# First phase in a new order: normalisations, casts and Relu on ScalarE, C rows in two banks, x loaded first

## What was changed

All of it is in the first phase. ScalarE does both layer norms as `rstd*x + shift`, where VectorE forms the negated mean and GpSimd multiplies it by `rstd`; ScalarE also does the three casts of the split and a Relu with bias in place of VectorE's add and maximum. The step size is then one add of 128x1024. The C row gets a second bank and is made a state ahead; the output projection gives up its own bank and uses `pr[1]`, later in the group. Each stage of the preparation moves: statistics two groups ahead, transposes at state 0, convolutions at 2 and 3, Silu at 4, 5 and 7, softplus at 11. The second layer norm of a group is spread over the next two groups. At the start, x is loaded first and the weights have three semaphores in place of one.

```diff
+        c_ps = [m.ps(f"c_ps{i}") for i in range(2)]
+        po = pr[1]
...
+                sp.dma_start(xt[:, 0, :, :], xv[0]).then_inc(x_in[0], 16)
+                sp.dma_start(ident[:, :], w["ident"]).then_inc(id_in, 16)
+                sp.dma_start(in_w[:, :], w["L0_attn_in_proj_w"]).then_inc(conv_in, 16)
...
                 def pre_rstd(g):
                     pool.wait_ge(var_ready, g + 1)
+                    at_least(pool, xn_ready, g)
+                    nc.gpsimd.tensor_tensor(rstd[:, :], ve[:, :], mhalf[:, :], ALU.pow).then_inc(in_rstd, 1)
+                    pool.wait_ge(in_rstd, g + 1)
+                    nc.gpsimd.tensor_tensor(shift_in[:, :], nmean[:, :], rstd[:, :], ALU.mult).then_inc(rstd_ready, 1)
...
                     n = g * NS + s
-                    at_least(pe, prod_rd, n)
-                    pe.matmul(c_ps[:, :], sel[:, NS + s, :], bc[p][:, :], start=True, stop=True).then_inc(cc_mm, 1)
+                    at_least(pe, prod_rd, n - 1)
+                    pe.matmul(c_ps[s % 2][:, :], sel[:, NS + s, :], bc[p][:, :], start=True, stop=True).then_inc(cc_mm, 1)
...
                 def out_proj(g):
                     pe.wait_ge(yg_rd, g + 1)
-                    at_least(pe, on_rd, g)
+                    pe.wait_ge(pos_rd, min(g + 3, NG))
...
+                def pre_norm(g):
+                    act.wait_ge(rstd_ready, g + 1)
+                    at_least(act, xT_ps, g)
+                    for c in range(NCH):
+                        last = nc.scalar.activation(xn[:, c, :], xt[:, g, c, :], ACT.Identity,
+                                                    bias=shift_in[:, c:c + 1], scale=rstd[:, c:c + 1])
+                    last.then_inc(xn_ready, 1)
...
+                def bc_mid(g, p):
+
+                    act.wait_ge(rest_rd, g + 1)
+                    nc.scalar.copy(mid[64:96, :], rest[64:96, :]).then_inc(mid_rd, 1)
+                    nc.scalar.copy(bc[p][32:64, :], rest[32:64, :])
...
+                    at_least(act, dt_rd, 2 * g)
+                    for h in range(H):
+                        last = nc.scalar.activation(above[:, h, :], pr[h][:, :], ACT.Relu, bias=dt_b[:, h:h + 1])
+                    last.then_inc(pos_rd, 1)
...
-                    pre_own.mark(dve.tensor_scalar(flat, pr[h][:, :], dt_b[:, h:h + 1], 0.0, ALU.add, ALU.max))
-                    pre_own.settle()
-                    dve.tensor_tensor(flat, flat, lnp[:, h, :], ALU.add).then_inc(dt_rd, 1)
...
+                    dve.tensor_tensor(dt[p][:, :, :, :].rearrange("p h q t -> p h (q t)"), above[:, :, :], lnp[:, :, :],
+                                      ALU.add).then_inc(dt_rd, 2)
...
+                def body(g, p, first=False, last=0):
                     for k in range(NS // 2):
+                        if last < 2:
                             if k == 5:
                                 split(g + 1, 1 - p)
                             if k == 6:
+                                split_low(g + 1)
+                            if k == 7:
+                                step_size(g + 1, 1 - p)
+                        if last < 1 and k == 4:
+                            pre_stats(g + 2, p, 8 * (g + 2 - p) + 16)
+                        if k == 7 and not first:
+                            post_stats(g - 1)
+                        if k == 1 and g > 1:
+                            post_add(g - 2, p, 8 * (g - 2 - p))
                         scan(g, p, 2 * k)
                         scan(g, p, 2 * k + 1)
+                        if k == 0 and not first:
+                            gate(g - 1, 1 - p)
                         times_c(g, p, 2 * k)
```

More of the change, by code:

```diff
@@ L266, in phase_mamba @@
         e_abs = m.sb("e_abs", [P, H, GT])
+        above = m.sb("above", [P, H, GT])
         lnp = m.sb("lnp", [P, H, GT])
@@ L300, in phase_mamba @@
         void_rd, filled = m.sem("void_rd"), m.sem("filled")
-        NW = 11
+        in_rstd, out_rstd = m.sem("in_rstd"), m.sem("out_rstd")
+        on_act, mid_rd, rest2_rd = m.sem("on_act"), m.sem("mid_rd"), m.sem("rest2_rd")
+        NW = 8
         with nc.Block() as block:
@@ L362, in step @@
                     nc.gpsimd.tensor_tensor(bu[s % 4][:, :, :], dtu[p][:, :, :], b2, ALU.mult).then_inc(bu_rd, 1)
-                def body(g, p, first=False, last=False):
+                def body(g, p, first=False, last=0):
                     for s in range(3, NS, 2):
                         step(g, p, s)
[L367 to L371, removed]
+                        if s == 11 and last < 1:
+                            pre_rstd(g + 2)
+                    if not first:
+                        post_rstd(g - 1)
+                    if last < 2:
                         step(g + 1, 1 - p, 1)
+                pool.wait_ge(mhalf_rd, 1)
                 pre_rstd(0)
+                pre_rstd(1)
                 step(0, 0, 1)
                 body(0, 0, first=True)
[L377 to L380, removed]
+                for g in range(1, NG - 2):
+                    body(g, g % 2)
+                body(NG - 2, 0, last=1)
+                body(NG - 1, 1, last=2)
                 post_rstd(NG - 1)
@@ L468, in body @@
                 def body(g, p, first=False, last=False):
+                    q = 1 - p
                     for s in range(NS):
-                        c_row(g, p, s)
+                        if s + 1 < NS:
+                            c_row(g, p, s + 1)
+                        elif not last:
+                            c_row(g + 1, q, 0)
                         if s + B_AHEAD + 1 < NS:
@@ L474, in body @@
                         elif not last:
-                            b_row(g + 1, 1 - p, s + B_AHEAD + 1 - NS)
+                            b_row(g + 1, q, s + B_AHEAD + 1 - NS)
                         if s > 0:
                             add_state(g, p, s - 1)
-                        if s == 3 and not first:
+                        if s == 12 and not first:
                             out_proj(g - 1)
                         if not last:
+                            if s == 0:
+                                transposes(g + 1, q)
                             if s == 2:
-                                transposes(g + 1, 1 - p)
-                            if 3 <= s < 7:
-                                inner(g + 1, 1 - p, (s - 3) // 2, range(KC // 2) if s % 2 else range(KC // 2, KC))
+                                inner(g + 1, q, 0)
+                            if s == 3:
+                                inner(g + 1, q, 1)
+                            if s == 5:
+                                inner(g + 1, q, 2)
+                                inner(g + 1, q, 3)
                             if s == 7:
[L486 to L489, removed]
+                                project(g + 1, q)
                             if s == 9:
-                                step_size(g + 1, 1 - p, 0)
-                                step_size(g + 1, 1 - p, 1)
+                                step_size(g + 1, q, 0)
+                            if s == 10:
+                                step_size(g + 1, q, 1)
                     add_state(g, p, NS - 1)
                     add_skip(g, p)
+                pe.wait_ge(id_in, 16)
                 transposes(0, 0)
+                pe.wait_ge(conv_rd, 1)
                 for j in range(4):
                     inner(0, 0, j)
+                pe.wait_ge(w_ready, 1)
                 project(0, 0)
@@ L501, in _ @@
                 step_size(0, 0, 1)
-                for s in range(2):
+                for s in range(B_AHEAD + 1):
                     b_row(0, 0, s)
-                b_row(0, 0, 2)
+                c_row(0, 0, 0)
                 body(0, 0, first=True)
[L506 to L513, removed]
+                for g in range(1, NG - 1):
+                    body(g, g % 2)
                 body(NG - 1, 1, last=True)
@@ L518, in _, with post_norm, bc_low @@
             def _(act):
-                act.wait_ge(w_in, 16 * NW)
-                nc.scalar.activation(a_neg[:, :, :], a_neg[:, :, :], ACT.Exp).then_inc(a_exp, 1)
                 own = Steps(act, act_step, per=3)
+                def pre_norm(g):
[5 more added lines that the diff above has]
+                    last.then_inc(xn_ready, 1)
+                def post_norm(g):
+                    act.wait_ge(orstd_ready, g + 1)
+                    at_least(act, on_rd, g)
+                    for c in range(NCH):
+                        last = nc.scalar.activation(on[:, c, :], po[:, c * P:(c + 1) * P], ACT.Identity,
+                                                    bias=shift_out[:, c:c + 1], scale=orstd[:, c:c + 1])
+                    last.then_inc(on_act, 1)
+                def bc_mid(g, p):
+                    act.wait_ge(rest_rd, g + 1)
+                    nc.scalar.copy(mid[64:96, :], rest[64:96, :]).then_inc(mid_rd, 1)
+                    nc.scalar.copy(bc[p][32:64, :], rest[32:64, :])
+                def bc_low(g, p):
```

(97 more changed lines are left out.)

66 lines of the change are left out of this document (26 added, 40 removed).

## The program it belongs to

```python
x = x + _layernorm(_L0_attn_ref(_layernorm(x), ...))
...
xz = x @ in_proj_w
xb, z = jnp.split(xz, 2, axis=-1)
xb = jax.nn.silu(_causal_depthwise_conv(xb, conv_w, conv_b))
proj = xb @ x_proj_w
dt = jax.nn.softplus(proj[..., :DT_RANK] @ dt_proj_w + dt_proj_b)
b = proj[..., DT_RANK:DT_RANK + D_STATE]
c = proj[..., DT_RANK + D_STATE:]
a = -jnp.exp(A_log)
def step(state, ts):
    u_t, dt_t, b_t, c_t = ts
    da = jnp.exp(dt_t[:, :, None] * a)
    dbu = dt_t[:, :, None] * b_t[:, None, :] * u_t[:, :, None]
    state = da * state + dbu
    y_t = jnp.einsum('bds,bs->bd', state, c_t)
    return (state, y_t)
...
y = (y + D_param * xb) * jax.nn.silu(z)
return y @ out_proj_w
```

## Baseline

| | before |
|---|---|
| time, median of three runs | 2719.86 us |
| profiled execution: time / span | 2721.97 us / 2720.2 us |
| busy over the span: TensorE, VectorE | 2097.8 us (77%), 1932.5 us (71%) |
| busy over the span: ScalarE, GpSimd | 1261.1 us (46%), 647.5 us (24%) |
| mean granted TensorE clock | 0.883 |
| first phase, first to last VectorE instruction | 1.01 to 686.51 us |

### Profiler output for the unedited kernel

How to read it: one execution, slowest core, us unless ns; L and a number is a source line. 1 busy time by engine, 2 the same in 40 slices (tenths; PEclk the granted TensorE clock), 3 DMA queues, 4 the chain that set the end, 5 groups by cost and what they waited for, 6 DMA issues and landing times. The chain is left out here.

```text
span 2720.2 us, 41520 instructions
## 1 busy us (share of the span) xinstructions
PE 2097.8 (77%) x13856; PEld 1211.4 (45%) x13856; DVE 1932.5 (71%) x4608; ACT 1261.1 (46%) x2770; POOL 647.5 (24%) x575
## 2 busy tenths in 40 slices
PE   4777777777388888884980757999996789999966
PEld 1233333232244444442430524666664456666644
DVE  5999999998256666651214776888883478888746
ACT  3455444452033333331433105777772267877722
POOL 1222232232002122111441132333320033333211
PEclk8888888888599989895995878999997989999978
DMA  7000000000100000002414021000001100000020
GB/s 245 0 4 4 4 4 0 4 4 4 50 3 15 13 13 17 13 15 60 151 54 141 16 74 32 13 13 13 13 7 54 55 5 13 9 13 13 7 85 24
DMA packets 108419, 86.91 MB, mean 32 GB/s; under 512 B 13060, under 2 KB 93199, under 8 KB 107984
## 3 DMA queue, kind: packets, MB, share of 16 engines
q1 hardware_dynamic: 104112, 76.21, 9.3%
q0 software_dynamic: 4096, 8.06, 0.9%
HBM read 44.46 MB, written 40.15 MB: 31 GB/s over the span
## 5 line engine op out<-in xcount | busy, mean ns | idle before, releaser
L451 PE MATMUL m_ps_y_ps<-m_prod,m_ident 128*128 128x512 f32 x512 | 289.1, 696 | 21.1 <-DVE m_yg L718 21.1
L702 DVE TENSOR_TENSOR_SCAN m_hs<-m_da,m_bu 128x1024 f32<-128x1024 f32 x128 | 299.1, 2378 | 0.2
L1339 DVE TENSOR_REDUCE a_mpad<-a_ps_s 128x4 f32<-128x1024 f32 x128 | 156.9, 1226 | 166.2 <-PE a_ps_s L981 166.2
L1215 ACT ACTIVATE a_pt<-a_ps_s 128x1024 f32<-128x1024 f32 x128 | 131.0, 1024 | 281.8 <-PE a_ps_s L989 260.0
L362 POOL TENSOR_TENSOR m_bu<-m_dtu,m_bsb 128x1024 f32<-128x1024 f32 x64 | 151.2, 2363 | 451.1 <-ACT m_bsb L567 234.7
L981 PE MATMUL a_ps_s<-a_kT,a_qT 32*128 32x256 f32 x1024 | 198.1, 463 | 73.2 <-DVE a_mpad L1339 65.8
L2557 ACT ACTIVATE l_pe<-l_ps_s,l_nbias,l_qs 128x192 f32<-128x192 f32 (+1 forms) x512 | 244.6, 487 | 10.9 <-DVE l_nbias L2694 8.7
L2389 PE MATMUL l_ps_s<-l_kT,l_qT 128*128 128x192 f32 (+1 forms) x1024 | 221.0, 321 | 0.0
L989 PE MATMUL a_ps_s<-a_qT,a_kT 32*128 32x256 f32 x1024 | 196.1, 461 | 2.8 <-ACT a_pt L1215 2.6
L2389 PEld LDWEIGHTS l_ps_s<-l_kT,l_qT 128*128 128x128 f32 x1024 | 154.7, 191 | 50.9 <-issue 39.8
L576 ACT ACTIVATE m_da<-m_dt,m_a_neg 128x510 f32<-128x510 f32 x256 | 166.0, 713 | 12.8 <-DVE m_hs L702 12.1
(11 more groups left out here) (316 smaller groups left out, 4876.3 us busy)
## 6 DMA issues: line engine op xcount, KB each, us to landing
slots<-m_void SPq DMA_DIRECT2D x16, 516.0 KB, 6.6
e_xs<-slots SPq DMA_DIRECT2D x16, 258.0 KB
ys<-m_void SPq DMA_DIRECT2D x8, 512.0 KB, 6.7
e_w<-in_w SPq DMA_DIRECT2D x16, 256.0 KB, 3.5
e_yy<-ys SPq DMA_DIRECT2D x16, 256.0 KB, 5.4
l_rt<-r SPq DMA_DIRECT2D x32, 128.0 KB, 2.3
r<-l_ro SPq DMA_DIRECT2D x32, 128.0 KB, 1.8
f_rt<-r SPq DMA_DIRECT2D x16, 256.0 KB, 3.0
```

The lines of the kernel that those rows point to most:

```text
L451: last = pe.matmul(y_ps[h][:, :], ident[:, :], prod[s % 2][:, h, :], start=(s == 0), stop=False)
L702: dve.tensor_tensor_scan(hs[s % 2][:, :, :].rearrange("p h t -> p (h t)"), da[s % 4][:, :, :, :].rearrange("p h q t -> p (h q t)"), bu[s % ...
L1339: dve.tensor_reduce(dst, s1[:, :, :], AX.X, ALU.max, negate=True).then_inc(max_rd, 1)
```

## Forecast, written ahead of the run

The prediction took VectorE to bound the first phase: net 6.3 us saved per group, 44 over seven groups, plus 7 at the start, minus 1 in the tail, makes 50 us, so 2670 us, range 2654 to 2690.

## Timing with the edit

Run time went down by 1.8%.

The changed kernel takes 2674.56 us (median of 8 runs, 2665.57 to 2679.15), the kernel before 2722.31 us beside it (2718.58 to 2723.07). The ratio is 0.982, 95% interval 0.9804 to 0.9836: 47.8 us less by the medians. The profiled execution spans 2672.5 us, against 2720.2 before. The whole difference lies in the first phase: its last VectorE instruction ends at 638.68 us, 47.8 us earlier than the 686.51 of before.

The account below looks back on a forecast made before the run.

Parts of the forecast that it names:

- VectorE is the limit, so work that leaves it leaves the time.: First phase: VectorE works 82.2 us of an 84 us stretch, so a 512-token group costs what VectorE does for it.
- The rows that leave VectorE, 5.6 us per group.: First phase: add-and-max, both normalisations and three casts leave VectorE, 33.4 us over six groups, 5.6 per group.
- Some 6 us per group of added work fit into ScalarE.: First phase: the added ScalarE work, some 6 us per group, fits into its idle half without stalling the scan.
- The two half adds become one wide add at 1226 ns, 1.1 us per group saved.: Step size: two 1160 ns adds become one, priced like the equally wide product at 1226 ns, saving 1.1 us per group.
- The waits removed and the new ones cancel, 1 us per group each.: First phase: waits at C row, normalisation, casts and adds go, 1.0 us per group; new waits cost perhaps 1.
- Start 7 us, tail 1 us.: Start gains 7 us, x first, less 2 to 3 for ScalarE's chain; tail loses about 1 to a GpSimd multiply.
- The feared block: First phase: TensorE or ScalarE blocks on new waits at low clock, scan starves 8 us per group, about 2730 us; slower: 0.04.

## Review

### Why the prediction was right, and which terms were not

The main cause of the measured 47.8 us: between the first scan and the last product VectorE, the limiting engine of the first phase, is busy 50.5 us less (613.5 to 563.0 us). Of that, 40.5 us are rows that moved to ScalarE, and 12.3 us are scans that GpSimd no longer holds up; the dearer add (2.0) and the negations of the mean (2.2) take some of it back, and 1.9 us fall to no row. Waits give 9.4 us back (idle 11.3 to 20.7 us), the start adds 8.7 us and the tail takes 2.0. More than half of the gain needs no moved work: with all the work put back on VectorE and the rest of the change kept (order, second C bank, x first, one wide add), the kernel took 2694.86 us, 28.1 less than before; in its profiled execution the start was 12.1 us shorter and the loop 11.9. With the work moved and the old order kept, it took 2702.38 us, 20.6 less.

*VectorE is the limit, so work that leaves it leaves the time.* This was right for the new order, and too simple for the old one. In the changed kernel, putting the two normalisations back made VectorE 13.4 us busier and the loop 16.9 us longer in the profiled execution; the medians of the whole kernel differ by 7.7 us. In the old order VectorE was busy 31.9 us less and the loop only 19.8 us shorter, since waits grew by 12.1; another 14.2 us went into the product of the step size, which GpSimd held up there (3261 ns instead of 1225).

*The rows that leave VectorE, 5.6 us per group.* Right: the same rows over seven groups are 40.5 us, or 5.8 per group, and all are gone; two negations of the mean cost 2.2. Some 4.1 us of the 40.5 were GpSimd's hold-up of the first cast, which took 1007 ns before and 417 with the work back at its new place.

*Some 6 us per group of added work fit into ScalarE.* Right in its outcome: the moved rows took 6.2 us per group. The 28 more table loads, another 35.9 us in the loop, had no term, but ScalarE had the room.

*The two half adds become one wide add at 1226 ns, 1.1 us per group saved.* Wrong: the wide add took 2471 ns, so that it cost 2.0 us instead of saving 7.7. The step took the price from a row of the same shape that ran while GpSimd was idle. The add begins while GpSimd multiplies; moving it behind the statistics brought it to 1419 ns, and the kernel to 2649.97 us (on another chip, where the kernel before took 2713.05).

*The waits removed and the new ones cancel, 1 us per group each.* Wrong by 9.4 us. The removed part was near, 8.6 us over seven groups, 5.6 of it at the C row. But the new ones are 18.0 us: VectorE waits 7.1 us at the product and 10.9 at the gate, nearly all of it for TensorE's sum over the states. At the gate it waits in six groups of seven, each time after a stretch in which TensorE was granted 0.74 to 0.79 of its clock; with the statistics moved ahead of the step size, six of seven groups had the full clock there and the gate's wait fell to 2.3 us.

*Not in the prediction: the scans become 12.3 us shorter.* They had been stretched by GpSimd's multiplication, which ScalarE's late copies had made late; the busy share of VectorE from which the prediction starts counts this as work. With all the work back on VectorE and the rest of the change kept they take the same 286.8 us; moving the work without the order leaves 299.3. On its own, though, this is worth little in the old order: with only the transposes earlier the scans fell to 285.9 us and the time stayed (ratio 0.999, 0.9979 to 1.0002), as the wait for the single C bank rose to 13.3 us. That the second bank is what frees the shorter scans in the new order is likely from this, but the bank alone was not run.

*Start 7 us, tail 1 us.* Measured 8.7 and 2.0. With x first the statistics began at 3.72 us and the convolutions at 10.46, as forecast. ScalarE's longer chain gave back about 3.4 us, a little more than the 2 to 3 forecast: with the work back on VectorE the first scan came at 35.83 us, in the changed kernel at 39.26. The tail's loss is mostly TensorE's later sum and not the extra GpSimd multiplication, which took 0.20 us.

So the forecast of 50 us came out at 47.8 with two terms too good by 9.7 (add) and 9.4 us (waits) and one missing by 12.3 us (scans); part of its closeness is luck, since these offset each other. The feared block, TensorE stalling the scan for 8 us in every group at a stretch of low clock, came on a much smaller scale: at the gate, at a lowered clock, with 1.66 to 1.87 us in six groups.

### What to carry to other kernels

When VectorE is full, list its rows by operand place as well as by length: here an instruction with two SBUF operands took longer where it began behind one of GpSimd's (the add 2.64 us instead of 1.22, a pair of scans 6.49 instead of 4.47), so price a new or wider one from the place where it will stand, and look at the row of the same operation in an idle stretch only as the lower bound. Moving work off the limit paid better when the order moved with it: in the old order 12.1 of the 31.9 us that left VectorE came back as waits, in the new 9.4 of 50.5. A freed microsecond on one engine is worth little where the next limit stands right behind it: in the old order 10.7 us less work on VectorE, by shorter scans, made the loop 2.8 us shorter, because of a single PSUM bank between TensorE and VectorE. And where the limiting engine waits for TensorE, look at the granted clock just before: the same eight matmuls took 3.60 us or 5.14 here.

### What was not expected of the hardware

GpSimd loses as well as VectorE: its multiplication of 128x4 elements takes 0.20 us at the start and 4.80 us on average in the loop, where it meets a pair of scans. GpSimd's timeline in one group of the changed kernel:

```profile
228.73 1.01 POOL L354 TENSOR_TENSOR m_rstd<-m_ve,m_mhalf 128x4 f32<-128x4 f32 x1
229.82 4.80 POOL L356 TENSOR_TENSOR m_shift_in<-m_nmean,m_rstd 128x4 f32<-128x4 f32 x1
234.77 2.37 POOL L373 TENSOR_TENSOR m_bu<-m_dtu,m_bsb 128x1024 f32<-128x1024 f32 x1
```

It ends at 234.62 us, where VectorE's pair of scans ends (230.16 + 4.46), and the drive behind it starts only then.

The changed kernel's runs spread over 13.6 us, those of the kernel before beside them over 4.5. The shorter runs have the higher mean granted clock (0.896 at 2666.24 us, 0.890 at 2679.15). What sets the clock from run to run was not tried.
